# Expert results scattered to token order, and a combine that reads plain rows

## The edit

The blocks' results go straight to token order. Dispatch makes, beside `rows_of`, a list `home`: for every slot the row of its pair in a table of 2 x 6272 token rows (first choices, then second choices), or a spare row behind them for a padded slot. In experts SyncE no longer stores; GpSimd scatters each block's rows with two indirect transfers, in a loop that issues the gather of block b + 2 and then the scatter of block b. Ahead of its first gathers it scatters both result buffers, cleared to zero, to spare rows. Combine reads each token's two rows with two plain transfers a chunk. The clearing of the slots' tail in dispatch goes away.

```diff
 def dispatch
-        clear, cleared, filled = ph.sb("clear", [128, TAIL_ROWS * D]), ph.sem("cleared"), ph.sem("filled")
+        trash, trashi = ph.sb("trash", [128, SLOT_COLS + 4]), ph.sb("trashi", [128, SLOT_COLS + 4], I32)
...
-            sp.dma_start(dram["ys"][2 * NP:SLOTS, :].rearrange("(p r) w -> p (r w)", p=128), clear[:, :]).then_inc(filled, 16)
...
+            pool.iota(trashi[:, :], pattern=[[128, SLOT_COLS + 4]], base=2 * NP + 1, channel_multiplier=1)
             pool.drain().then_inc(consts, 1)
-            pool.memset(clear[:, :], 0.0).then_inc(cleared, 1)
...
-            dve.tensor_copy(keep["slot"][:, :, :], sloti[:, :, :].rearrange("p t q -> p q t"))
...
+            dve.scalar_tensor_tensor(pad[:, :], who[:, :], 0.5, trash[:, 0:SLOT_COLS], ALU.is_lt, ALU.mult)
             dve.tensor_scalar(second[:, :], who[:, :], NP + 0.5, float(NP), ALU.is_gt, ALU.mult)
             dve.tensor_scalar(who[:, :], who[:, :], 1.0, None, ALU.subtract)
             dve.drain()
+            dve.tensor_tensor(pad[:, :], pad[:, :], who[:, :], ALU.add)
             dve.tensor_tensor(second[:, :], who[:, :], second[:, :], ALU.subtract)
             dve.drain()
+            dve.tensor_copy(keep["home"][:, 0:SLOT_COLS], pad[:, :])
+            dve.tensor_scalar(keep["home"][:, SLOT_COLS:SLOT_COLS + 4], trash[:, SLOT_COLS:SLOT_COLS + 4], 1.0, None, ALU.subtract)
 def experts
         @block.sync
-            def put(b, k, turn, next_weights):
-                next_weights()
-                sp.wait_ge(y_ready, b + 1)
-                sp.sem_inc(tick, 1)
-                sp.dma_start(dram["ys"][bass.ds(b * BLOCK, BLOCK), :].rearrange("(t p) w -> p t w", p=128),
-                             y[k][:, :, :]).then_inc(store[k], 16)
...
-            ahead(sp, load_weights, put)
...
+            with sp.Fori(0, turns(sp)) as i:
+                for k in range(2):
+                    load_weights(i * 2 + k, k)
         @block.gpsimd
-            ahead(pool, gather, lambda b, k, turn, next_gather: next_gather())
+            def scatter(b, k):
+                pool.wait_ge(y_ready, b + 1)
+                pool.sem_inc(pair, 1)
+                for t in range(BT):
+                    pool.indirect_dma_start(
+                        out=dram["ys"], out_offset=bass.IndirectOffsetOnAxis(ap=home[k][:, t:t + 1], axis=0),
+                        in_=y[k][:, t, :], in_offset=None).then_inc(store[k], 16)
+            pool.wait_ge(h_used2, 2)
+            for k in range(2):
+                for t in range(BT):
+                    pool.indirect_dma_start(
+                        out=dram["ys"], out_offset=bass.IndirectOffsetOnAxis(ap=home[k][:, t:t + 1], axis=0),
+                        in_=y[k][:, t, :], in_offset=None).then_inc(store[k], 16)
+            m = all_but_one(pool)
+            gather(0, 0, 0)
+            gather(1, 1, 0)
+            with pool.Fori(0, m) as i:
+                for k in range(2):
+                    gather(i * 2 + (k + 2), k, i + 1)
+                    scatter(i * 2 + k, k)
+            for k in range(2):
+                scatter(m * 2 + k, k)
+            for k in range(2):
+                pool.wait_ge(store[k], m * (16 * BT) + 2 * 16 * BT)
+                pool.sem_inc(pair, 1)
         @block.vector
                 dve.tensor_copy(idx[k][:, :], keep["rows_of"][:, k * BT:(k + 1) * BT])
+                dve.tensor_copy(home[k][:, :], keep["home"][:, SLOT_COLS + k * BT:SLOT_COLS + (k + 1) * BT])
+                dve.memset(y[k][:, :, :], 0.0)
             dve.drain().then_inc(h_used2, 2)
...
                 dve.wait_ge(y_done, b + 1)
-                dve.wait_ge(store[k], turn * 16 + 16)
+                dve.wait_ge(store[k], turn * (16 * BT) + 16 * BT)
+                dve.tensor_copy(home[k][:, :], keep["home"][:, bass.ds(b * BT, BT)])
 def combine
         @block.gpsimd
-                    pool.wait_ge(idx_ready, c + 1)
                     pool.sem_inc(ptick, 1)
                     for q in range(2):
-                        for t in range(CT):
-                            pool.indirect_dma_start(
-                                out=ya[k][:, q, t, :], out_offset=None, in_=dram["ys"],
-                                in_offset=bass.IndirectOffsetOnAxis(ap=idx[k][:, q * CT + t:q * CT + t + 1], axis=0)) \
-                                .then_inc(y_in[k], 16)
+                        pool.dma_start(ya[k][:, q, :, :], chunk_rows(dram["ys"][q * NP:(q + 1) * NP, :], c)).then_inc(y_in[k], 16)
         @block.scalar
-                act.activation(idx[k][:, :].rearrange("p (q t) -> p q t", q=2),
-                               keep["slot"][:, :, bass.ds(c * CT, CT)], ACT.Copy).then_inc(idx_ready, 1)
 def program
-        "h": scratch("h", [NP, D]), "ys": scratch("y_slots", [SLOTS, D]),
+        "h": scratch("h", [NP, D]), "ys": scratch("y_tokens", [2 * NP + SLOTS + 512, D]),
```

More of the change, by code:

```diff
@@ L60 @@
 SLOT_COLS = SLOTS // 128
-TAIL_ROWS = (SLOTS - 2 * NP) // 128
 CAPACITY = float(-(-N * 5 // (4 * EXPERTS)))
@@ L1340, in dispatch @@
         is_col = [ph.sb(f"is_col{k}", [NT, PER, SLOT_COLS]) for k in range(2)]
-        who, second = (ph.sb(n, [128, SLOT_COLS]) for n in ("who", "second"))
+        who, second, pad = (ph.sb(n, [128, SLOT_COLS]) for n in ("who", "second", "pad"))
         lane, lanef = ph.sb("lane", [NT, 1], I32), ph.sb("lanef", [NT, 1])
@@ L1352, in _ @@
             sp.dma_start(tri[:, :], io["upper"]).then_inc(tri_in, 16)
-            sp.wait_ge(cleared, 1)
-            sp.dma_start(dram["ys"][2 * NP:SLOTS, :].rearrange("(p r) w -> p (r w)", p=128), clear[:, :]).then_inc(filled, 16)
             sp.wait_ge(slots, 1)
@@ L1359, in _ @@
             sp.wait_ge(tab, 32)
-            sp.wait_ge(filled, 16)
         @block.gpsimd
@@ L1394, in _ @@
             dve.tensor_copy(line[:, :], linei[:, :])
+            dve.tensor_copy(trash[:, :], trashi[:, :])
             dve.memset(keep["rows_of"][:, SLOT_COLS:SLOT_COLS + 4], 0.0)
@@ L1500, in experts @@
         idx = [ph.sb(f"idx{k}", [128, BT], I32) for k in range(2)]
+        home = [ph.sb(f"home{k}", [128, BT], I32) for k in range(2)]
         names = ("in0 in1 tr_done hT_ready hid_done g_ready y_done y_ready store0 store1 block_used2 "
@@ L1529, in _, with load_weights @@
         def _(sp):
-            def load_weights(b, k, turn):
+            def load_weights(b, k):
                 e = sp.value_load(keep["blktab"][0:1, bass.ds(b, 1)], min_val=0, max_val=EXPERTS - 1)
@@ L1540, in load_weights @@
                     sp.dma_start(t[:, :, :] if len(t.shape) == 3 else t[:, :], ap).then_inc(ins[k], 16)
-            def put(b, k, turn, next_weights):
-                next_weights()
-                sp.wait_ge(y_ready, b + 1)
-                sp.sem_inc(tick, 1)
-                sp.dma_start(dram["ys"][bass.ds(b * BLOCK, BLOCK), :].rearrange("(t p) w -> p t w", p=128),
-                             y[k][:, :, :]).then_inc(store[k], 16)
-            for k in range(2):
-                sp.sem_inc(store[k], 16)
-            ahead(sp, load_weights, put)
[L1551 to L1554, removed]
+            with sp.Fori(0, turns(sp)) as i:
+                for k in range(2):
+                    load_weights(i * 2 + k, k)
         @block.gpsimd
@@ L1646, in combine @@
         y = ph.sb("y", [NT, CT, D])
-        idx = [ph.sb(f"idx{k}", [NT, 2 * CT], I32) for k in range(2)]
         stats, rstd = ph.sb("stats", [NT, CT, 6]), ph.sb("rstd", [NT, CT])
@@ L1650, in combine @@
         names = ("x1_in0 x1_in1 y_in0 y_in1 used2 x2_ready var_ready std_ready h2_ready x2_store0 x2_store1 h2_store0 "
-                 "h2_store1 tick ptick atick idx_ready").split()
+                 "h2_store1 tick ptick atick").split()
         (x1_in0, x1_in1, y_in0, y_in1, used2, x2_ready, var_ready, std_ready, h2_ready, x2_store0, x2_store1, h2_store0,
-         h2_store1, tick, ptick, atick, idx_ready) = (ph.sem(n) for n in names)
+         h2_store1, tick, ptick, atick) = (ph.sem(n) for n in names)
         x1_in, y_in, x2_store, h2_store = (x1_in0, x1_in1), (y_in0, y_in1), (x2_store0, x2_store1), (h2_store0, h2_store1)
@@ L1714, in add @@
             def add(c, k, used):
-                dve.wait_ge(y_in[k], used * (16 * 2 * CT) + 16 * 2 * CT)
+                dve.wait_ge(y_in[k], used * 32 + 32)
                 dve.tensor_tensor(y[:, :, :], ya[k][:, 0, :, :], ya[k][:, 1, :, :], ALU.add)
@@ L2506, in program @@
             "expert_w": kp.sb("expert_w", [128, 2]), "mask": kp.sb("mask", [NT, CHUNKS * CT, EXPERTS]),
-            "rows_of": kp.sb("rows_of", [128, SLOT_COLS + 4], I32), "slot": kp.sb("slot", [NT, 2, CHUNKS * CT], I32),
+            "rows_of": kp.sb("rows_of", [128, SLOT_COLS + 4], I32), "home": kp.sb("home", [128, SLOT_COLS + 4], I32),
             "blktab": kp.sb("blktab", [1, MAX_BLOCKS + 2], I32),
```

## The program it belongs to

```python
gate_scores = x @ Wg + bg
_, idx = jax.lax.top_k(gate_scores, K)                       # K = 2 of E = 8
mask = jax.nn.one_hot(idx, E, dtype=x.dtype).sum(axis=-2)
h = jax.nn.gelu(jnp.einsum('td,edh->teh', xf, W1) + b1[None], approximate=False)
y = jnp.einsum('teh,ehd->ted', h, W2) + b2[None]             # D = 256, H = 512
out = jnp.einsum('ted,te->td', y, mf)
...
x = x + _L0_ffn_ref(_layernorm(x, axis=-1)[None], ...)[0]
x = x + _L1_gnn_ref(_layernorm(x, axis=-1), ...)
```

## The kernel as it stood

| what | value |
|---|---|
| median of 3 runs | 4640.63 us (4634.57 to 4642.79) |
| the profiled execution's own time | 4644.7 us |
| span of its profile | 4642.9 us |
| PE busy | 2941.7 us (63%) |
| POOL busy | 2606.1 us (56%) |
| DVE busy / ACT busy | 1619.2 us (35%) / 1511.2 us (33%) |
| mean DMA rate over the span | 134 GB/s |
| first expert gather issued | 2544.27 us after the span's start |

### One profiled run, no edit

The page is one execution under the profiler, slowest core; times in us unless marked ns, Lnnn a source line. Parts: engine busy times, 40 slices in busy tenths (PEclk is TensorE's granted clock), DMA queues, the critical chain, the costliest instruction groups (busy, mean ns, idle before and its releaser), DMA issues. The chain is left out here.

```text
span 4642.9 us, 69063 instructions
## 1 busy us (share of the span) xinstructions
PE 2941.7 (63%) x15198; PEld 2039.5 (44%) x15198; DVE 1619.2 (35%) x5479; ACT 1511.2 (33%) x4827; POOL 2606.1 (56%) x2704
## 2 busy tenths in 40 slices
PE   3257677767536656655544888802666766663999
PEld 2146555555423333333333777701344444442666
DVE  5244444444222223223287111143232233323222
ACT  2133333333222333233210222212455555552223
POOL 1177777777277777777430222166777777770221
PEclk9677877777767777777756999955888888885999
DMA  5367777777455555555351666665555555552111
GB/s 167 85 134 147 140 147 146 146 139 150 72 134 129 131 132 130 130 131 132 101 160 64 187 197 197 194 178 161 146 146 145 145 147 146 145 145 63 59 54 53
DMA packets 402771, 621.34 MB, mean 134 GB/s; under 512 B 109544, under 2 KB 279692, under 8 KB 401874
## 3 DMA queue, kind: packets, MB, share of 16 engines
q0 software_dynamic: 132416, 371.60, 34.4%
q1 hardware_dynamic: 234066, 209.92, 16.5%
q10 hardware_dynamic: 36160, 38.56, 2.8%
HBM read 510.91 MB, written 108.89 MB: 133 GB/s over the span
## 5 line engine op out<-in xcount | busy, mean ns | idle before, releaser
L756 PE MATMUL walk_ps_part<-walk_rows,walk_whot 128*80 128x129 f32 (+1 forms) x4704 | 1019.8, 362 | 0.0
L606 POOL DMA_INDIRECT walk_rows<-z_one_head,walk_idx x784 | 747.6, 954 | 318.9 <-issue 233.0
L606 POOL DMA_INDIRECT walk_rows<-z_two_heads,walk_idx x784 | 749.6, 956 | 308.4 <-issue 233.8
L1883 POOL DMA_INDIRECT walk_rows<-h,walk_idx x784 | 746.2, 952 | 261.2 <-issue 237.5
L756 PEld LDWEIGHTS walk_ps_part<-walk_rows,walk_whot 128*80 128x80 f32 x4704 | 679.7, 174 | 213.7 <-issue 150.6
L2029 PE MATMUL walk_ps_part<-walk_rows,walk_whot 128*80 128x257 f32 x1568 | 507.9, 462 | 324.4 <-DMA walk_rows<-h,walk_idx 286.6
L714 PE MATMUL walk_ps_row_scores<-keep_ident,walk_rows 128*32 128x128 f32 (+1 forms) x98 | 36.4, 372 | 791.3 <-DMA walk_rows<-z_one_head,walk_idx 420.9
L2029 PEld LDWEIGHTS walk_ps_part<-walk_rows,walk_whot 128*80 128x80 f32 x1568 | 262.9, 183 | 501.9 <-issue 465.1
L643 ACT ACTIVATE walk_whot<-walk_hot,walk_w 128x80 f32<-128x80 f32 x1568 | 405.7, 347 | 20.8 <-ACT walk_w L634 20.8
L714 PEld LDWEIGHTS walk_ps_row_scores<-keep_ident,walk_rows 128*32 128x32 f32 (+1 forms) x98 | 9.8, 100 | 822.0 <-issue 822.0
L1562 POOL DMA_INDIRECT exp_h<-h,exp_idx x108 | 102.5, 949 | 416.3 <-DVE exp_idx L1624 335.2
(11 more groups left out here) (374 smaller groups left out, 4521.0 us busy)
## 6 DMA issues: line engine op xcount, KB each, us to landing
exp_w<-in_ffn_W SPq DMA_DIRECT2D x108, 512.0 KB
walk_dstB<-dst SPq DMA_DIRECT2D x208, 160.0 KB
agg<-walk_window ACTq DMA_DIRECT2D x198, 80.3 KB
y_slots<-exp_y SPq DMA_DIRECT2D x54, 256.0 KB, 2.3
walk_rows<-z_two_heads,walk_idx POOLq DMA_INDIRECT x784
walk_rows<-z_one_head,walk_idx POOLq DMA_INDIRECT x784
walk_rows<-h,walk_idx POOLq DMA_INDIRECT x784
agg<-walk_window ACTq DMA_DIRECT2D x99, 80.6 KB
```

What stands on the lines that cost most here:

```text
L606: pool.indirect_dma_start(out=Z[k // 2][:, k % 2 * GROUP_TILES + t, :], out_offset=None, in_=table, in_offset=bass.IndirectOffsetOnAxis(ap ...
L756: last = pe.matmul(P[k % 2][0:WIN, cols], S[k % HOTS][:, h, t, :], Z[k // 2][:, k % 2 * GROUP_TILES + t, h * HS:h * HS + HW], start=t == 0 ...
L1883: pool.indirect_dma_start(out=Z[k // 2][:, k % 2 * GROUP_TILES + t, :], out_offset=None, in_=table, in_offset=bass.IndirectOffsetOnAxis(ap ...
```

## A guess before measuring

TensorE, waiting on late weights, was to pace the experts, and the DMA engines the changed combine. 4640.6 - 30 (experts) - 36 (combine) + 8 (edges) = 4582.6; predicted 4582 us, range 4550 to 4622.

## Timing with the edit

New time over old: 0.9846, so faster.

The changed kernel takes 4567.85 us (median of 8 runs, 4558.53 to 4572.23) against 4637.76 us before: a ratio of 0.9846, 95% interval 0.9835 to 0.9857, 70 us.

| stage, us in the trace | before | after | difference |
|---|---|---|---|
| two attention walks | 2300.1 | 2301.9 | +1.8 |
| post, dispatch | 242.9 | 241.0 | -1.9 |
| experts | 485.0 | 452.9 | -32.1 |
| combine | 169.5 | 116.7 | -52.8 |
| third walk, routing | 1100.6 | 1095.5 | -5.1 |

What follows compares the result with a forecast made beforehand.

Steps and rivals of the forecast that it cites:

- The weights came late, and that made TensorE wait.: Expert stage: next weights about 1.4 us earlier in each of 54 blocks; 30 of TensorE's 51.9 us wait gained.
- That discount: Expert stage: scatters meet the weights in the DMA engines, so only 30 of the 51.9 us count as gained.
- Edges: 6 us at the start, 2 us for the last scatter.: Expert stage: scatters of zeros ahead of the first gather add about 6 us, the last scatter 2 us.
- The combine becomes bound by the DMA engines: 128 of 160 us.: Combine: plain transfers replace gathers; DMA share 0.9 gives 128 us, first chunk some 4 us sooner; 36 us gained.
- Slower if scattered rows hold the weights up.: Expert stage: each of 54 blocks starts 1.5 us later (+81), 4694 us in all; slower by over 0.2% given 0.07.

## Afterwards

### Why the prediction was right in kind and short in size

The main cause of the 70 us: the combine no longer waits for GpSimd to issue eight indexed gathers a chunk (50 us), and the expert weights are issued 0.39 us after a block's results instead of 1.83 us (about 48 us in the trace, of which a slower start and end of the stage take back 16: four scatters of zeros ahead of the first gather, and GpSimd's DRAIN behind the last scatter). The forecast was 4582 us from 30 us in the experts, 36 in the combine and 8 lost at the edges, 58 in all; 4567.85 us came out. In the traces the same three terms are 48, 53 and 16, 85 in all: the two gains were put too low and the loss at half its size, so the errors partly cancelled, and the forecast stands nearer to the result than its terms do.

*The weights came late, and that made TensorE wait.* Right. The gain was put at 30 us because scattered rows would meet the weights in the DMA engines. That discount was the mistake: beside the scatters a block's weights took 6.25 us from issue to landing, 6.46 before; the wait fell by 41.8 us, and the products themselves took 6.0 us less (224.8 + 223.7 to 220.2 + 222.3 us busy), the granted clock rising from 0.98 to 0.99. Six traces set lateness against wait. Lateness is the time from the end of a block's results to the issue of the next weights, and landing the time from that issue until the last of their transfers has landed (medians over 52 blocks):

| kernel | late by, us | landing, us | TensorE's wait for weights, us | experts, us |
|---|---|---|---|---|
| changed kernel | 0.39 | 6.25 | 10.1 | 452.9 |
| changed, expert's number read after the wait | 1.04 | 6.47 | 30.1 | 473.4 |
| before | 1.83 | 6.46 | 51.9 | 485.0 |
| changed, one-row store and number read ahead of the weights | 1.98 | 6.56 | 61.5 | 513.7 |
| before, weights issued ahead of the store, one queue | 0.41 | 6.84 | 21.9 | 449.3 |
| before, store moved to GpSimd as one plain transfer | 0.40 | 7.06 | 22.8 | 457.6 |

In the first four rows each microsecond of lateness costs some 30 us of waiting over 54 blocks. Turning the order round on SyncE alone made the kernel 33 us faster than before, with no scatter and no second queue; the scatter wasn't needed for this part. The last two kernels wait 12 to 13 us longer than the changed one at the same lateness, and their weights land 0.6 to 0.8 us later. Their gathers go out 0.5 us ahead of the weights (order turned round) or 1.5 us behind them (store on GpSimd), in the changed kernel 3.1 us behind; whether that is why was not tried.

The Trainium skill ("DMA: Bandwidth & Descriptors", Latency and other measured facts) gives `tensor_load` a floor of about 600 ns. The trace with the expert's number read after the wait does not bear that floor out: the read is a TENSOR_LOAD of 0.27 us there (median of 54), and with the register instructions around it the weights went out 0.65 us later.

*Edges: 6 us at the start, 2 us for the last scatter.* The start was right: 4.9 us, and 4.2 us came back when the gathers went first. The end was wrong: 11.4 us. The scatter's own issue and landing were counted, but the stage's end was not. With the scatter the combine began 14.8 us after the last results, with a plain store from GpSimd 11.0 us, with a store from SyncE 3.4 us, in the kernel before and with its order turned. The barrier waits for GpSimd's DRAIN: it starts when GpSimd's last transfer has landed, and lasts 9.2 us in all five traces with scatters and 6.7 us with the plain store. In the kernel before it lasted 11.4 us, but behind the last gather, while TensorE still worked. Why it takes that long no trace shows.

*The combine becomes bound by the DMA engines: 128 of 160 us.* Half right. GpSimd's issues were the limit: with the indexed gathers put back over the same ordered rows, the combine took 165.8 us instead of 116.7, and the kernel 50 us more. The failed step is that the DMA engines would set the pace, at an estimated share of 0.9. The share went to 1.00 at 291 GB/s, and VectorE, busy 82 of 100 us, sets the pace at 7.1 to 7.4 us a chunk with 0.7 us of waits for DMA after the first chunk. Its 83 us of work stood in the prediction, but were taken as no limit. The whole stage, up to the third walk's first instruction, also is 169.5 us, not 160, and became 116.7 us.

The Trainium skill ("Perfetto Trace Analysis", DMA Optimizations) says that a bottleneck in descriptor generation shows as an issuing engine busy with slices. This trace agrees: GpSimd was busy 103 of 150 us in the old combine, with the DMA share at 0.72.

*Slower if scattered rows hold the weights up.* This was put at a loss of 81 us. They did not: the wait for weights fell to 10.1 us, with scatters landing 5.1 us after issue.

What stays open: the two traces differ by 90 us and the medians by 70. The traced execution of the changed kernel (4554.81 us) is faster than all of its eight timed ones, and that of before (4644.7 us) slower than all of its own. Of the 90 us the experts and the combine hold 85; where the timed executions lose the rest no run shows.

### What to carry to other kernels

Measure how long after a buffer comes free its next load is issued: an order of instructions on an idle queue engine cost 33 us here. Put register reads ahead of the wait and loads ahead of stores. Where a consumer gathers by index many times a chunk and the producer writes each row once, let the producer scatter, since the indexed issues then hide behind matmuls; and look at what stands last ahead of a barrier: GpSimd's DRAIN cost 9.2 us behind its own last transfers, and nothing while matmuls still ran.

### What the runs showed of the hardware

An indexed transfer costs GpSimd about the same in either direction (974 ns a gather, 982 ns a scatter in the changed kernel), and ordered rows fetched by index took nearly as long as scattered ones (165.8 against 169.5 us of combine). A stage that ended on GpSimd's transfers reached the next one 7.6 to 11.4 us later than one that ended on SyncE's, and a GpSimd DRAIN of 6.7 to 9.2 us held its barrier. The two attention walks, with unchanged code, took between 2287.9 and 2315.5 us in eight traces of kernels that differ elsewhere.
